# Scores of a transformer tower: one stacked matmul per head pair, with rows laid out by DMA through DRAM

**Trace summary.** One profiled execution on the slowest core, in us unless ns is written; L12 is line 12 of the kernel. 1 busy time (PEld: TensorE's weight loads), 2 busy tenths in 40 slices (PEclk: granted clock), 3 DMA queues, 4 the chain that ended last, 5 costly groups with the idle time before them and its releaser, 6 DMA issues.

```text
span 3467.7 us, 79516 instructions
## 1 busy us (share of the span) xinstructions
PE 3155.3 (91%) x25344; PEld 2726.1 (79%) x25344; DVE 2576.5 (74%) x5948; ACT 1796.8 (52%) x6982; POOL 1447.6 (42%) x1939
## 2 busy tenths in 40 slices
PE   0008999999999999999999999999999999999998
PEld 0006888888888888888888888888888888888887
DVE  8976777777777777777777777777777777777764
ACT  1004555555555555555555555555555555555553
POOL 3012444444444444444444444444444444444433
PEclk9999999999999999999999999999999999999999
DMA  8631011101110111011101110111011101110110
GB/s 295 239 134 25 20 23 26 23 20 23 25 24 20 23 26 23 20 23 26 23 20 23 26 24 20 23 25 24 20 23 24 25 20 23 23 26 20 23 20 10
DMA packets 115652, 130.11 MB, mean 38 GB/s; under 512 B 13404, under 2 KB 103660, under 8 KB 115204
## 3 DMA queue, kind: packets, MB, share of 16 engines
q1 hardware_dynamic: 99488, 101.84, 12.8%
q0 software_dynamic: 6144, 16.79, 1.7%
q10 hardware_dynamic: 9572, 5.91, 0.6%
HBM read 74.15 MB, written 16.78 MB: 26 GB/s over the span
## 4 chain that ended last, share of the span: by engine, by line
PE 90%; DVE 5%; issue 3%; DMA 1%; POOL 0%; ACT 0%; SPq 0%; DVEq 0%; POOLq 0%
PE b_g L848 11%; PE b_g L850 9%; PE b_g L849 8%; PE b_ct L896 8%; PE b_pt L881 6%; PE b_s L850 5%; PE b_s L849 5%; PE b_s L848 5%; PE b_y L848 4%; PE b_y L849 4%; PE b_y L850 4%; PE b_s L867 4%; DVE lows L561 3%; PE b_m L1017 2%; PE b_m L848 2%
## 5 line engine op out<-in xcount | busy, mean ns | idle before, releaser
L449 ACT ACTIVATE early<-b_s,nm 128x128 f32<-128x128 f32 x2048 | 723.4, 366 | 405.1 <-DVE nm L643 394.5
L368 POOL TENSOR_TENSOR hh_lo<-late,hh_hi 128x256 fp32r<-128x256 f32 x640 | 471.6, 737 | 740.1 <-ACT hh_hi L462 734.3
L848 PE MATMUL b_g<-z2T_hi,gu_w_hi 128*128 128x256 f32 x2560 | 773.1, 302 | 0.0
L850 PE MATMUL b_g<-z2T_hi,gu_w_lo 128*128 128x256 f32 x2560 | 715.9, 280 | 0.0
L849 PE MATMUL b_g<-z2T_lo,gu_w_hi 128*128 128x256 f32 x2560 | 714.6, 279 | 0.0
L364 POOL TENSOR_TENSOR late<-late 128x256 f32<-128x256 f32 x512 | 391.7, 765 | 697.3 <-ACT late L529 369.0
L687 DVE SCALAR_TENSOR_TENSOR late<-late,b_g 128x256 f32<-128x256 f32 x640 | 268.4, 419 | 422.4 <-ACT late L537 410.1
L848 PEld LDWEIGHTS b_g<-z2T_hi,gu_w_hi 128*128 128x128 f32 x2560 | 483.0, 189 | 87.8 <-issue 62.6
L849 PEld LDWEIGHTS b_g<-z2T_lo,gu_w_hi 128*128 128x128 f32 x2560 | 484.0, 189 | 0.0
L850 PEld LDWEIGHTS b_g<-z2T_hi,gu_w_lo 128*128 128x128 f32 x2560 | 483.3, 189 | 0.0
L643 DVE TENSOR_REDUCE nm<-b_s 128x4 f32<-128x512 f32 x512 | 351.2, 686 | 91.9 <-PE b_s L850 91.7
(11 more groups left out here) (147 smaller groups left out, 7154.8 us busy)
## 6 DMA issues: line engine op xcount, KB each, us to landing
early<-in_table SPq DMA_DIRECT2D x58, 866.5 KB, 4.3
kbd<-early SPq DMA_DIRECT2D x512, 64.0 KB, 2.5
out<-late SPq DMA_DIRECT2D x64, 256.0 KB, 2.1
late<-in_table,gi POOLq DMA_INDIRECT x128, 2.9
late<-in_down ACTq DMA_DIRECT2D x1, 1024.0 KB
late<-in_gate ACTq DMA_DIRECT2D x2, 512.0 KB
late<-in_up ACTq DMA_DIRECT2D x2, 512.0 KB
late<-in_wq ACTq DMA_DIRECT2D x1, 256.0 KB
```

Of the source, the lines that this page charges most:

```text
L368: pool.tensor_tensor(hh[1][:, u % HBUF, :], hw[:, u % 2, :], hh[0][:, u % HBUF, :].bitcast(F32), ALU.subtract).then_inc(h_lo, 1)
L449: act.activation(pr[:, q % PRS, j, :], b_s[q % 2][:, SEQ * j:SEQ * j + SEQ], ACT.Exp, bias=nm[:, q, j:j + 1], accum_out=sm[:, s, hd:hd + 1 ...
L848: pe.matmul(dst, lhs[0], rhs[0], start=start, stop=False, **kw)
L850: return pe.matmul(dst, lhs[1], rhs[0], start=False, stop=stop, **kw)
```

**Starting point.**

| what | value |
|---|---|
| time, median of 3 | 3471.71 us (3470.62 to 3474.3) |
| span of the profiled execution | 3467.7 us |
| PE (TensorE) busy | 3155.3 us, 91% |
| DVE (VectorE) busy | 2576.5 us, 74% |
| ACT (ScalarE) busy | 1796.8 us, 52% |
| POOL (GpSimd) busy | 1447.6 us, 42% |
| chain that ended last | PE 90%, DVE 5%, issue 3% |
| bytes per second in the first slice of 40, the table's load | 295 GB/s |
| granted clock, 264 to 268, 268 to 272, 272 to 276 us | 1.00, 0.81, 0.76 |
| PE busy in the same stretches of 4 us | 1.65, 0.93, 3.11 us |
| granted clock, 2000 to 2051 us | 1.00 |

**Computes.**

```python
q = (x @ Wq.T + bq).reshape(B, S, N_HEADS, D_K)      # 16 heads, D_K = 16
k = (x @ Wk.T + bk).reshape(B, S, N_HEADS, D_K)
...
scores = jnp.einsum('bqhd,bkhd->bhqk', q, k) * SCALE
mask = _local_mask(S)[None, None]
scores = jnp.where(mask, scores, jnp.float32(-10000.0))
```

**Patch.** The score operands get a new layout. For a pair of heads, 96 contraction rows hold three blocks of 32 rows (two heads of 16): K as hi, lo, hi in `kst`, with zeros where the other head's columns are, and Q as hi, hi, lo in `qst`. One matmul of 256 columns then scores a pair, so a quad has the mask and two matmuls. The rows get there in two moves: `kT` and `qT`, both parts of each, are stored to DRAM, and nine DMAs read them back, six for K and three for Q. All are issued on SyncE. The cleared tile is half as large.

```diff
+PAIRS = HEADS // 2
+STACK = 3 * 2 * DK
...
-        zT, qT = pair("zT", [P, KT, GT]), pair("qT", [P, KT, GT])
-        kT = early_view(2, GS, KT, SEQ)
-
-        kbd = sb("kbd", [P, 2, GS, KT, HT, SEQ], F32R)
+        zT = pair("zT", [P, KT, GT])
+        qT_both = sb("qT", [P, 2, KT, GT], F32R)
+        qT = [qT_both[:, part] for part in range(2)]
+        k_rows = nc.dram_tensor("k_rows", (2, HEADS, DK, GT), F32, kind="Internal").ap()
+        q_rows = nc.dram_tensor("q_rows", (2, HEADS, DK, GT), F32, kind="Internal").ap()
+        kT = early_view(2, KT, GT)
+
+        kst = sb("kst", [P, PAIRS, 2, GT], F32R)
+        qst = sb("qst", [P, PAIRS, GT], F32R)
...
-        KBD = 16 * HT
+        KST, QST = 16 * 6, 16 * 3
...
                     sp.wait_ge(k_ready, at(e, KT, KT))
                     if later(e):
+                        sp.wait_ge(kst_ready, at(e - 1, KST, KST))
                         sp.wait_ge(s_done, at(e - 1, STEPS, STEPS))
-                    for j in range(HT):
-                        sp.dma_start(kbd[DK * j:DK * j + DK, :, :, :, j, :].bitcast(F32).rearrange("p c s t n -> p (c s t) n"),
-                                     kT[DK * j:DK * j + DK].rearrange("p c s t n -> p (c s t) n")).then_inc(kbd_ready, 16)
+                    sp.dma_start(k_rows.rearrange("c (t j) d n -> (j d) c t n", t=KT), kT).then_inc(k_rows_in, 16)
+                    sp.wait_ge(q_ready, at(e, KT, KT))
+                    if later(e):
+                        sp.wait_ge(qst_ready, at(e - 1, QST, QST))
+                    sp.dma_start(q_rows.rearrange("c (t j) d n -> (j d) c t n", t=KT), qT_both[:].bitcast(F32)).then_inc(q_rows_in, 16)
+
+                    sp.wait_ge(k_rows_in, at(e, 16, 16))
+                    for o in range(2):
+                        for block, part in ((0, 0), (1, 1), (2, 0)):
+                            row = 2 * DK * block + DK * o
+                            sp.dma_start(kst[row:row + DK, :, o, :].bitcast(F32),
+                                         k_rows[part].rearrange("(p o) d n -> o d p n", o=2)[o]).then_inc(kst_ready, 16)
+                    sp.wait_ge(q_rows_in, at(e, 16, 16))
+                    for block, part in ((0, 0), (1, 0), (2, 1)):
+                        row = 2 * DK * block
+                        sp.dma_start(qst[row:row + 2 * DK].bitcast(F32),
+                                     q_rows[part].rearrange("(p o) d n -> (o d) p n", o=2)).then_inc(qst_ready, 16)
...
             def scores(a, q):
                 s, c = divmod(q, QUADS)
                 if q == 0:
-                    pe.wait_ge(q_ready, at(a, KT, KT))
-                    pe.wait_ge(kbd_ready, at(a, KBD, KBD))
+                    pe.wait_ge(qst_ready, at(a, QST, QST))
+                    pe.wait_ge(kst_ready, at(a, KST, KST))
...
-                t, heads = c // 2, slice(c % 2 * 4, c % 2 * 4 + 4)
-                m = passes(b_s[q % 2][:], [x[:, t, SEQ * s:SEQ * s + SEQ] for x in qT],
-                           [kbd[:, part, s, t, heads, :].rearrange("p j n -> p (j n)") for part in range(2)], start=False)
+                for k in range(2):
+                    m = pe.matmul(b_s[q % 2][:, GT * k:GT * k + GT], qst[0:STACK, 2 * c + k, SEQ * s:SEQ * s + SEQ],
+                                  kst[0:STACK, 2 * c + k, :, SEQ * s:SEQ * s + SEQ], start=False, stop=(k == 1))
                 m.then_inc(s_done, 1)
```

More of the change, by code:

```diff
@@ L207, in build @@
             "stats2", "mean2", "var2", "rstd2", "z_ready", "hb_ready"))
-        z_posed, zT_hi, zT_ready, k_done, k_hi, k_ready, kbd_ready = (sem(n) for n in (
-            "z_posed", "zT_hi", "zT_ready", "k_done", "k_hi", "k_ready", "kbd_ready"))
-        q_done, q_hi, q_ready = (sem(n) for n in ("q_done", "q_hi", "q_ready"))
+        z_posed, zT_hi, zT_ready, k_done, k_hi, k_ready, kst_ready = (sem(n) for n in (
+            "z_posed", "zT_hi", "zT_ready", "k_done", "k_hi", "k_ready", "kst_ready"))
+        q_done, q_hi, q_ready, qst_ready = (sem(n) for n in ("q_done", "q_hi", "q_ready", "qst_ready"))
+        k_rows_in, q_rows_in = sem("k_rows_in"), sem("q_rows_in")
         v_done, v_ready, vpad_ready, vs_done, vs_ready = (sem(n) for n in (
@@ L305, in _ @@
             pool.memset(p10[:, :, E + 1:E + 2], -2.0).then_inc(consts, 1)
-            pool.memset(kbd[:].bitcast(F32), 0.0).then_inc(consts, 1)
+            pool.memset(kst[:].bitcast(F32), 0.0).then_inc(consts, 1)
             pool.wait_ge(w_load, W_LOADS)
@@ L502, in step @@
                             if later(e):
-                                act.wait_ge(kbd_ready, at(e - 1, KBD, KBD))
+                                act.wait_ge(kst_ready, at(e - 1, KST, KST))
                             for kt in range(KT):
-                                act.activation(kT[:, 0, :, kt, :].bitcast(F32R),
-                                               b_s[1][:, GT * kt:GT * kt + GT].rearrange("p (s n) -> p s n", s=GS),
+                                act.activation(kT[:, 0, kt, :].bitcast(F32R), b_s[1][:, GT * kt:GT * kt + GT],
                                                ACT.Identity, bias=bk_s[:, kt:kt + 1]).then_inc(k_hi, 1)
@@ L519, in step @@
                             act.wait_ge(q_done, at(e, 1, 1))
+                            if later(e):
+                                act.wait_ge(qst_ready, at(e - 1, QST, QST))
                             for kt in range(KT):
@@ L739, in step @@
                             dve.wait_ge(k_hi, at(e, KT, KT))
-                            dve.scalar_tensor_tensor(kT[:, 1, :, kt, :].bitcast(F32R),
-                                                     b_s[1][:, GT * kt:GT * kt + GT].rearrange("p (s n) -> p s n", s=GS),
-                                                     bk_s[:, kt:kt + 1], kT[:, 0, :, kt, :],
+                            dve.scalar_tensor_tensor(kT[:, 1, kt, :].bitcast(F32R), b_s[1][:, GT * kt:GT * kt + GT],
+                                                     bk_s[:, kt:kt + 1], kT[:, 0, kt, :],
                                                      ALU.add, ALU.subtract).then_inc(k_ready, 1)
```

**Predicted.** TensorE was taken to bound the kernel: 3.6 us a step saved against a 4.1 us wait, some 0.5 us more (30 us in all), plus up to 1 us a step for queue and clock. Predicted 3545 us, range 3430 to 3660.

**Outcome.** Slower: a run takes 14.1% more time than it did.

The changed kernel takes 3959.18 us (3954.98 to 3964.3, four runs) against 3473.01 us (3470.62 to 3475.81): ratio 1.1405, 95% interval 1.1389 to 1.1421. The forecast was 3545 us, 3430 to 3660.

What follows compares the result with a forecast made beforehand.

Steps and rivals of the forecast that it cites:

- TensorE bounds the kernel, and a new wait of it counts in full: Whole step of about 49 us: TensorE's pieces follow without a gap, scores included, so any new wait counts in full.
- What leaves TensorE counts in full, 3.6 us a step: Scores: three passes become two matmuls of 256 columns, saving 0.45 us a quad, 3.6 us a step, 230 us over 64 groups.
- VectorE's share: Later slots: they run shorter on TensorE, so VectorE's share there rises as well; no size given.
- Reads wait for q, and the path from q to the first scores becomes the longest: SyncE queue: waits for q before issuing any read, then issues ten DMAs; TensorE, ready at 2029.20 us, waits 4.1 us a step.
- A landing of 2.5 us after the last issue, and 2 MB at the 295 GB/s of the table's load: Q's arrival: last issue 2030.8 us plus 2.5 us gives 2033.3 us; by bytes, 7 us plus a landing of 2.1 us.
- the 4.1 us forecast: Before the first scores: TensorE waits from 2029.20 us until Q lands at 2033.3 us, 4.1 us a step, never given back.
- 0.70 us an issue: SyncE queue: ten DMAs issued at K's 0.70 us each (5.64 us for 8), the last going out at 2030.8 us.
- The forecast's strongest way to a faster kernel: SyncE issues: ten cost 0.39 us each, as the output's store; wait shrinks to 1.5 us, about 3340 us; faster 0.20.
- The clock, as part of up to 1 us: TensorE after its 4 us wait: clock may fall below full; shares up to 1 us a step with the mixed queue.
- some 1.1 us more a step: Whole step: wait exceeds saving by some 0.5 us, plus up to 1 us for the queue and the clock.
- the shared queue: SyncE queue: packets of stores and reads in one queue; shares the added up to 1 us a step with the clock.

**Why the prediction was wrong.**

The main cause, stated outright: TensorE waits in every step for the rows that come back from DRAM, and the wait is twice as long as forecast because each read-back writes only 16 or 32 neighbouring partitions and so moves slowly. With all nine reads left out, the stretch from the last scores of one group to the first of the next took 22.30 us a step in place of 30.64 us, so the wait adds 8.3 us to each step, and the kernel took 3323.09 us in place of 3959.18 us. With the same reads spread over 128 partitions the wait added 3.9 us and the kernel took 3665.1 us, so the few partitions account for 4.4 of the 8.3 us; with the same partitions and one run of 8 KB in place of eight pieces of 1 KB the kernel took 3917.24 us, so the pieces hardly count.

- **TensorE bounds the kernel, and a new wait of it counts in full: right.** All engines came to rest in the new wait, and no later part of the step gave its 8.3 us back.
- **What leaves TensorE counts in full, 3.6 us a step: right in size, not in what arrived.** A quad's three passes went from 0.69 to 0.24 us as forecast. Without the reads the step shrank from 49.6 to 47.4 us, by 2.2 us: on the faster TensorE the chain runs through VectorE and ScalarE for part of each step (TensorE's share of it fell from 90% to 54%), and of the eight slots with scores the first gave next to nothing and the seventh took longer. The forecast named VectorE's share but put no number to it.
- **Reads wait for q, and the path from q to the first scores becomes the longest: right.** The chain goes from q's low part over SyncE to Q's reads.
- **A landing of 2.5 us after the last issue, and 2 MB at the 295 GB/s of the table's load: this is the step that failed.** Q arrived 8.5 us after the last issue, and 13.9 us after q was ready in place of the 9.5 us forecast; so the wait added 8.3 us, twice the 4.1 us forecast. The 295 GB/s came from a load that writes all 128 partitions; the new reads ran at 112 GB/s (K, 16 partitions) and 207 GB/s (Q, 32 partitions) with the DMA engines occupied throughout, and at 255 to 266 GB/s when spread over 128. The 2.5 us came from K's old DMAs, which also write 16 partitions but hold 64 KB each; the reads are of 128 and 256 KB, and one of Q's landed 8.3 us after its issue, about half of it spent behind K's reads (4.1 us where K's were issued earlier).
- The Trainium skill states this dependence ("SBUF — State Buffer", section "Door 1: The DMA port swizzle"): a DMA's bandwidth depends on how many of 16 ports its partitions reach, with 104, 189 and 328 GB/s measured for partitions 0 to 15, 0 to 31 and 0 to 127 at 1 MiB. The rates here, 112 and 207 GB/s, lie within 10% of the first two; the third was not reached. That it is these ports, and which, no run here shows; that the partitions written decide, and not the pieces, the runs show.
- **0.70 us an issue: too much.** Ten issues from q on took 5.3 us and not 7. The forecast's strongest way to a faster kernel was cheap issues; they came halfway, and it did not matter, since the transfers and not the issues were then the longest part.
- **The clock, as part of up to 1 us: right in kind, too small.** TensorE idles, the granted clock falls to 0.50, and the first slot of work after the wait runs at 0.52. With TensorE kept busy in the wait the clock stayed at 1.00 and that slot took 2.78 in place of 4.76 us: 2.0 us a step.

The trace before held a nearer rate. K's eight old DMAs moved 95 GB/s while they were under way, a third of the table's load (busy times and counts of PE, PEld, DVE, ACT and POOL, then clock, DMA share, GB/s):

```profile
2020.00:2025.00 5.00, 5.00 (x46) 4.46 (x45) 3.98 (x9) 3.60 (x9) 2.48 (x4) 1.00 0.69 95
```

Whether their 16 partitions or the issue of one every 0.70 us held them to that, no run shows.

The sum by measured terms: 2.2 us saved, 8.3 us of wait, and 1.5 us more in the first slot give 7.6 us a step, 486 us over 64 groups. The 1.5 us are the clock's 2.0 us less half a microsecond that this slot saves only after a wait, 2.78 us in place of 3.27 us without the reads; that the other engines catch up during the wait would explain it, but this is argued and not shown.

Set against the forecast of some 1.1 us more a step, the miss is 6.5 us a step: 4.2 us from the wait, 1.4 us from the saving that did not arrive, and some 0.9 us from the first slot, where the forecast had about 0.6 us for the clock and the shared queue together. So the slow reads are the larger part of it but not all. With the reads spread over 128 partitions the wait was close to the 4.1 us forecast, and the kernel at 3665.1 us still took more than the 3660 us at the top of the range, by the other two terms.

Order was a minor cause. With K's reads issued ahead of the wait for q the kernel took 3849.79 us, 109 us less. More was not won, because Q's reads wait for q's store, which then landed behind K's slow reads, 6.2 us after its issue in place of 3.5 us.

What remains open: spread over 128 partitions the reads still left 3.9 us of wait a step. No run tried a layout that computes the right scores and also writes many partitions at once.

**What to carry to other kernels.**

Take the rate of a planned DMA from a transfer that writes the same number of partitions, not from the fastest one in the profile: here the same bytes moved at 112, 207 or 266 GB/s by the partitions written. A round trip through DRAM to save matmul passes has to leave less wait than it saves, and its wait on the bounding engine was paid twice here: 8.3 us as idle time, and 2.0 us more as slow clock afterwards. Work out what the second busiest engine leaves of a saving slot by slot before counting it in full; of 3.6 us a step, 2.2 us arrived.

**What the runs showed of the hardware.**

- DMAs into few partitions were slow even while the share of busy DMA engines read 1.16: the share told of occupation, not of bytes moved (112 GB/s there, 266 GB/s at a share of 0.90 with 128 partitions written).
- A store issued behind slow reads landed later: q's 512 KB took 6.2 us to land behind K's reads on the same queue, and 2.9 us with the reads left out. Whether the order in the queue or the shared DMA engines held it up, no run tells apart.
- A wait at the end of an unrolled loop can grow with what is added to the loop: with 36 more matmuls a step, one step in four took some 6 us more than its neighbours, where the kernel before shows about 2 us. The cause stays open.
